# A new order of loads at the start and of work at the feed-forward entry, and an end in smaller pieces

## The diff under test

At the start, xtop (the 256 top rows) is loaded in four pieces in place of six. The constants bc come by a casting transfer from GpSimd's queue once the first piece is in, which also does away with ScalarE's cast, and idm and cpk come behind the first x tile. TensorE runs 12 matmuls on zeros before the first small products (L250) and 10 behind them. At the feed-forward entry the subtractions that make T1, T2 and T4 for the last two row tiles stand later in VectorE's list, and the down-weight loads 4 and 5 are issued at m = 2 behind the weight loads 3 to 5. In the attention phases the side work stands behind the matmuls of each step. In the last block, tiles 3 to 5 are taken in two pieces, 6 in three, 7 in four; the small sums of tiles 0 to 6 run on GpSimd, the bias on ScalarE, and the variance is folded into the logarithm; row tiles 0 and 2 and the right half of 6 are added and stored through VectorE and the sync queue, the left half of 6 by the accumulating transfer.

```diff
-    XCUT = [(0, R), (R, R + MQ), (R + MQ, D)]
+    XCUT = [(0, R), (R, D)]
     xtop_ld = {}
     for k, (lo, hi) in enumerate(XCUT):
         for jt in range(2):
             xtop_ld[(jt, k)] = pg.dma(
                 "sync", f"xt{jt}{k}", xr[:, 2 + jt, lo:hi],
                 t_xtop.ap()[jt * P:(jt + 1) * P, lo:hi])
-    bc_ld = pg.dma("scalar", "bc", stg[:, 0:2, :, :], t_bc.ap()[:, 0:2])
-    idm_ld = pg.dma("scalar", "idm", idm[:, :, :], t_idm.ap())
-    cpk_ld = pg.dma("scalar", "cpk", cpk[:, :], t_cpk.ap())
+    bc_t = pg.dma("gpsimd", "bc", bcb[:, :, :, :], t_bc.ap()[:, 0:2],
+                  [xtop_ld[(0, 0)]])
...
-    load_x(0, [xtop_ld[(0, 2)]])
+    load_x(0, [xtop_ld[(0, 1)]])
+    idm_ld = pg.dma("sync", "idm", idm[:, :, :], t_idm.ap())
+    cpk_ld = pg.dma("sync", "cpk", cpk[:, :], t_cpk.ap())
     load_x(1)
...
-    bc_t = pg.ac(lambda e: e.copy(bcb[:, :, :, :], stg[:, 0:2, :, :]), [bc_ld])
+    idle_t = pg.dv(lambda e: e.memset(att[:, NT - 1, 0:MQ], 0.0))
+    def idle(n, after):
+        for k in range(n):
+            pg.pe(lambda e: e.matmul(
+                ps[:, 3, :], att[:, NT - 1, 0:P], att[:, NT - 1, 0:MQ],
+                start=True, stop=True), after if k == 0 else (), sig=False)
+    idle(12, [idle_t, xtop_ld[(0, 0)]])
...
+    idle(10, [])
...
-            [t0_tok[(i, q)], s_tok[i], x1_tok.get(i - 2), bc_t, *amx_t])
+            [t0_tok[(i, q)], s_tok[i], x1_tok.get(i - 2), *amx_t])
...
-        if dt >= 4:
-            for out, in0, in1 in ((T1, B12, B11), (T2, B22, T1), (T4, B21, T2)):
-                bop_t[out] = pg.dv(lambda e, out=out, in0=in0, in1=in1:
-                                   e.tensor_tensor(
-                    bop[:, out, :, o:o + P], bop[:, in0, :, o:o + P],
-                    bop[:, in1, :, o:o + P], ALU.subtract),
-                    [*lnfT_t[0].values(), *lnfT_t[1].values(),
-                     bop_t.get(in1)])
         ltr_t[i] = t
+        if dt >= 4 and i < DT - 2:
+            t_sums(i)
+    def t_sums(i):
+        dt = ORD[i]
+        o = (dt % 4) * P
+        for out, in0, in1 in ((T1, B12, B11), (T2, B22, T1), (T4, B21, T2)):
+            bop_t[out] = pg.dv(lambda e, out=out, in0=in0, in1=in1:
+                               e.tensor_tensor(
+                bop[:, out, :, o:o + P], bop[:, in0, :, o:o + P],
+                bop[:, in1, :, o:o + P], ALU.subtract),
+                [*lnfT_t[0].values(), *lnfT_t[1].values(),
+                 bop_t.get(in1)])
...
         done = {t: 0 for t in ts}
         for nt in range(NT):
             score_mm(q, nt)
-            if nt % 2 == 1:
-                for f in side.get(nt // 2, ()):
-                    f()
             for t in ts:
                 i, tq, lo = t
                 if nt >= lo:
@@ -626,6 +641,9 @@
                     for k in range(done[t], upto):
                         t0_mm(i, tq, k)
                     done[t] = upto
+            if nt % 2 == 1:
+                for f in side.get(nt // 2, ()):
+                    f()
...
-    def acc_part(tt, k, bk):
-        ks = slice(k * MQ, (k + 1) * MQ)
-        acc_t[(tt, k)] = pg.dv(lambda e: e.tensor_tensor(
-            acc[:, tt, ks], acc[:, tt, ks], ps[:, bk, :], ALU.add),
-            [part_t[k], acc_t[tt]])
+    def acc_part(tt, ks, banks, name):
+        src = ps[:, banks[0]:banks[-1] + 1, :].rearrange("p a b -> p (a b)")
+        acc_t[(tt, name)] = pg.dv(lambda e: e.tensor_tensor(
+            acc[:, tt, ks], acc[:, tt, ks], src, ALU.add),
+            [part_t[banks[-1] % 4], acc_t[tt]])
+        for bk in banks:
+            tok_bank[bk] = (acc_t[(tt, name)],)
...
     norm_b_dv(last)
     norm_b_ac(last)
+    t_sums(last - 1)
     plain_post(0, 0, 0, 0, g0)
     plain_post(1, 0, 0, 1, u0)
     plain_post(0, 1, 0, 2, g1)
     plain_post(1, 1, 0, 3, u1)
     ltr(last)
+    t_sums(last)
...
-    for gi in range(DS):
+    for gi in range(4):
...
+            if m == 2:
+                for gi in range(4, DS):
+                    load_dw(gi, [spill[7], lnf_done[7]])
...
-    x1_at = {6: 0, 7: 1}
+    x1_at = {0: 0, 2: 1, 6: 2, 7: 3}
     x1_ld = {}
-    for tt in (6, 7):
-        x1_ld[tt] = pg.dma("sync", f"xo{tt}", x1r[:, x1_at[tt], :],
-                           t_y.ap()[tt * P:(tt + 1) * P, :],
+    for tt, s in x1_at.items():
+        lo = R if tt == 6 else 0
+        x1_ld[tt] = pg.dma("sync", f"xo{tt}", x1r[:, s, lo:],
+                           t_y.ap()[tt * P:(tt + 1) * P, lo:],
                            [spill[inv[tt]], w_free[NM - 1]])
...
+    def small(tt, fn, after):
+        return pg.dv(fn, after) if tt == LAST else pg.put(
+            "gpsimd", fn, after, "GP")
...
-        a = w_t[(tt, None)]
-        nm_t[tt] = pg.dv(lambda e: e.tensor_scalar_mul(
-            nmW[:, c], wsum[:, c], -1.0 / D), [a])
-        mq_t[tt] = pg.dv(lambda e: e.scalar_tensor_tensor(
-            vw[:, c], wsum[:, c], -1.0 / (D * D), wsum[:, c],
-            ALU.mult, ALU.mult), [a])
-    def variance(tt):
-        c = slice(tt, tt + 1)
-        vw_t[tt] = pg.dv(lambda e: e.scalar_tensor_tensor(
-            vw[:, c], wsq[:, c], 1.0 / D, vw[:, c], ALU.mult, ALU.add),
-            [mq_t[tt], sq_t[(tt, None)]])
+        nm_t[tt] = small(tt, lambda e: e.tensor_scalar_mul(
+            nmW[:, c], wsum[:, c], -1.0 / D), [w_t[(tt, None)]])
+        a = small(tt, lambda e: e.tensor_tensor(
+            mqW[:, c], nmW[:, c], nmW[:, c], ALU.mult), [nm_t[tt]])
+        mq_t[tt] = small(tt, lambda e: e.tensor_scalar(
+            vw[:, c], mqW[:, c], -1.0, EPS, ALU.mult, ALU.add), [a])
     def rstd(tt):
         c = slice(tt, tt + 1)
         a = pg.ac(lambda e: e.activation(
-            lnW[:, c], vw[:, c], AF.Ln, bias=eps_c[:, :]), [vw_t[tt]])
+            lnW[:, c], wsq[:, c], AF.Ln, scale=1.0 / D, bias=vw[:, c]),
+            [mq_t[tt], sq_t[(tt, None)]])
         rw_t[tt] = pg.ac(lambda e: e.activation(
             rW[:, c], lnW[:, c], AF.Exp, scale=-0.5), [a])
-    def bias(tt):
-        c = slice(tt, tt + 1)
-        bw_t[tt] = pg.dv(lambda e: e.scalar_tensor_tensor(
-            bW[:, c], nmW[:, c], rW[:, c], cN[:, c], ALU.mult, ALU.add),
-            [nm_t[tt], rw_t[tt], cn_t[inv[tt]]])
-    def normed(tt, k=None):
-        c = slice(tt, tt + 1)
-        ks = slice(0, D) if k is None else slice(k * MQ, (k + 1) * MQ)
-        nrm_t[(tt, k)] = pg.ac(lambda e: e.activation(
+        bw_t[tt] = pg.ac(lambda e: e.activation(
+            bW[:, c], nmW[:, c], AF.Identity, scale=rW[:, c],
+            bias=cN[:, c]), [nm_t[tt], rw_t[tt], cn_t[inv[tt]]])
...
-    def add_up(tt):
+    def add_up(tt, hi=D):
         pg.put("gpsimd", lambda e: e.dma_start(
-            t_y.ap()[tt * P:(tt + 1) * P, :], acc[:, tt, :],
-            accum_op=ALU.add), [nrm_t[(tt, None)], spill[inv[tt]]], "ya", 16)
-    def store(tt, lo, hi, after, sem):
+            t_y.ap()[tt * P:(tt + 1) * P, :hi], acc[:, tt, :hi],
+            accum_op=ALU.add), [nrm_t[tt], spill[inv[tt]]], "ya", 16)
...
+        n = len(PIECES[tt])
+        if tt == LAST:
+            return pg.dv(lambda e: e.reduce_sum(
+                out[:, tt:tt + 1], parts[:, tt, :], AX.X), after)
+        t = None
+        for k in range(1, n):
+            in0 = (parts[:, tt, 0:1] if k == 1 else out[:, tt:tt + 1])
+            t = small(tt, lambda e, k=k, in0=in0: e.tensor_tensor(
+                out[:, tt:tt + 1], in0, parts[:, tt, k:k + 1], ALU.add),
+                [*after, t])
+        return t
...
+    two, four = ((0, 1), (2, 3)), ((0, 0), (1, 1), (2, 2), (3, 3))
+    PIECES = {3: two, 4: two, 5: two, 6: ((0, 1), (2, 2), (3, 3)), 7: four}
...
     junk_t = [None]
-    for tt in range(DT - 2):
+    for tt in range(DT):
+        banks = (0, 1, 2, 3) if tt % 2 == 0 else (4, 5, 6, 7)
         if tt > 0:
-            banks = (0, 1, 2, 3) if tt % 2 == 0 else (4, 5, 6, 7)
-            t = down_mm(b, tt, banks, by_bank, never)
-            acc_add(b, tt, banks, t)
-        acc_t[(tt, None)] = acc_t[tt]
-        if tt >= 1:
-            variance(tt - 1)
-            rstd(tt - 1)
-        scaled(tt)
-        squares(tt)
-        means(tt)
-        if tt >= 1:
-            bias(tt - 1)
+            ends_at = [hi for lo, hi in PIECES.get(tt, ())]
+            t = down_mm(b, tt, banks, by_bank,
+                        lambda li, hc: hc in ends_at and li == BLKS[b] - 1)
+        if tt not in PIECES:
+            if tt > 0:
+                acc_add(b, tt, banks, t)
+                rstd(tt - 1)
+            whole(tt)
+            if tt > 0:
+                normed(tt - 1)
+            if tt == 2:
+                add_up(1)
+                store(0, 0, R)
+                store(0, R, D)
+            continue
+        taken(tt, 0)
+        summed(tt, 0)
+        if tt in (4, 5):
+            store(2, (tt - 4) * R, (tt - 3) * R)
+        taken(tt, 1)
+        rstd(tt - 1)
+        if tt < LAST:
             normed(tt - 1)
-            add_up(tt - 1)
-    def part(tt, k):
-        acc_part(tt, k, 4 * (tt % 2) + k)
```

(153 more changed lines are left out.)

## The program it belongs to

```python
def attn(Z):                      # Z: (4, 2048, 2048)
    X, Y = Z[:, :256, :], Z[:, 256:, :]
    U = einsum('ij,bjn->bin', B_l, X)
    W = einsum('ij,bjn->bin', C_l, X)
    att = relu(einsum('bdn,bdm->bnm', U, W)); att[:, 2047, 2047] = 0
    X_out = X + einsum('ij,bjm->bim', A_l, einsum('bdn,bnm->bdm', X, att))
    Y_out = Y + r_l * einsum('bdn,bnm->bdm', Y, att)
    return concatenate([X_out, Y_out], axis=1)
def ffn(x):                       # 2048 -> 5632 -> 2048
    g = einsum('th,ih->ti', x, gate_w) * gate_s
    u = einsum('th,ih->ti', x, up_w) * up_s
    return einsum('ti,hi->th', silu(g) * u, down_w) * down_s
x = x + layernorm(attn(layernorm(x)))
x = x + layernorm(ffn(layernorm(x)))
```

## The kernel as it stood

| | before |
|---|---|
| time, median of 3 runs | 1055.78 us (1053.21 to 1227.72) |
| the profiled execution's own time | 1055.02 us |
| its span, slowest core | 1053.5 us (cores 1049.5 to 1053.5) |
| TensorE busy | 1006.6 us (96%) |
| VectorE busy | 591.6 us (56%) |
| ScalarE busy | 289.5 us (27%) |
| GpSimd busy | 52.1 us (5%) |
| chain of waits, share of TensorE | 81% |
| mean DMA | 96 GB/s |

### Profiler output for the unedited kernel

How to read it: one execution, slowest core, us unless ns; L and a number is a source line. 1 busy time by engine, 2 the same in 40 slices (tenths; PEclk the granted TensorE clock), 3 DMA queues, 4 the chain that set the end, 5 groups by cost and what they waited for, 6 DMA issues and landing times.

```text
span 1053.5 us, 12922 instructions; the slowest of 8 cores (1049.5 to 1053.5 us)
## 1 busy us (share of the span) xinstructions
PE 1006.6 (96%) x4868; PEld 461.8 (44%) x4868; DVE 591.6 (56%) x814; ACT 289.5 (27%) x427; POOL 52.1 (5%) x98
## 2 busy tenths in 40 slices
PE   2899999999999999999999999999999999999993
PEld 0345554444444444444444444444444444444441
DVE  3656667445646555654655555654555555555577
ACT  3555666622112012111112112111112121112266
POOL 0000000100001001001001001010010010001010
PEclk9999999999999999999999999999999999999997
DMA  7602331794234625626527329229238247338479
GB/s 210 144 1 110 113 138 50 149 162 81 46 69 79 116 52 87 114 41 104 97 40 123 77 40 147 54 40 159 41 53 147 40 73 128 49 71 162 119 120 200
DMA packets 18636, 101.35 MB, mean 96 GB/s; under 512 B 2192, under 2 KB 2320, under 8 KB 9744
## 3 DMA queue, kind: packets, MB, share of 16 engines
q0 software_dynamic: 13536, 75.50, 42.0%
q1 hardware_dynamic: 4608, 24.38, 6.5%
q10 hardware_dynamic: 432, 0.64, 0.3%
HBM read 152.95 MB, written 16.78 MB: 161 GB/s over the span
## 4 chain that ended last, share of the span: by engine, by line
PE 81%; DMA 5%; DVE 5%; ACT 5%; issue 3%; POOL 0%; DVEq 0%; ACTq 0%; SPq 0%; POOLq 0%
PE ps L799 45%; PE ps L837 28%; PE ps L443 4%; DMA dwb<-dw 3%; PE ps L412 2%; DMA wr<-gu 1%; DVE xr L508 1%; ACT lc L545 1%; DMA xr<-xtop 1%; ACT lc L468 1%; ACT pc L334 1%; PE ps L732 1%; ACT bop L340 1%; DVE acc L826 0%; DVE att L426 0%
## 5 line engine op out<-in xcount | busy, mean ns | idle before, releaser
L799 PE MATMUL ps<-bop,wr 128*128 128x512 bf16 x2352 | 520.0, 379 | 1.7 <-DMA wr<-gu 1.7
L799 PEld LDWEIGHTS ps<-bop,wr 128*128 128x128 bf16 x2352 | 229.9, 98 | 279.3 <-issue 2.5
L837 PE MATMUL ps<-dwb,hdn 128*128 128x512 bf16 x1344 | 307.2, 379 | 1.0 <-DMA dwb<-dw 0.9
L852 DVE TENSOR_TENSOR acc<-acc,ps 128x2048 f32<-128x2048 f32 x70 | 160.2, 2288 | 213.2 <-PE ps L837 213.2
L837 PEld LDWEIGHTS ps<-dwb,hdn 128*128 128x128 bf16 x1344 | 131.3, 98 | 160.5 <-issue 2.9
L772 ACT COPY tmp<-ps 128x512 f32<-128x512 f32 x126 | 73.3, 582 | 347.7 <-PE ps L799 347.7
L780 DVE TENSOR_TENSOR tmp<-tmp,ps 128x512 f32<-128x512 f32 x126 | 86.5, 686 | 92.1 <-ACT tmp L772 46.0
L759 DVE TENSOR_TENSOR wr<-wr 128x1024 bf16<-128x1024 bf16 x168 | 114.2, 686 | 8.2 <-DMA wr<-gu 3.7
L443 PE MATMUL ps<-att,xT 128*128 128x512 bf16 x512 | 117.4, 379 | 0.5 <-DVE xT L341 0.5
L710 ACT ACTIVATE sg<-tmp,cpks 128x512 bf16<-128x512 f32 x63 | 45.5, 722 | 239.7 <-DVE tmp L780 239.7
L443 PEld LDWEIGHTS ps<-att,xT 128*128 128x128 bf16 x512 | 49.5, 98 | 58.2 <-issue 1.0
(11 more groups left out here) (93 smaller groups left out, 390.5 us busy)
## 6 DMA issues: line engine op xcount, KB each, us to landing
wr<-gu POOLq DMA_DIRECT2D x44, 1024.0 KB, 9.7
dwb<-dw POOLq DMA_DIRECT2D x42, 512.0 KB, 18.0
xr<-x SPq DMA_DIRECT2D x8, 1024.0 KB, 6.1
y<-xr SPq DMA_DIRECT2D x8, 1024.0 KB, 3.9
y<-acc POOLq DMA_DIRECT2D x6, 1024.0 KB, 8.8
x1r<-y SPq DMA_DIRECT2D x2, 1024.0 KB, 6.0
xr<-xtop SPq DMA_DIRECT2D x2, 512.0 KB, 9.1
xr<-xtop SPq DMA_DIRECT2D x4, 256.0 KB, 11.5
```

The lines of the kernel that those rows point to most:

```text
L799: t = pg.pe(lambda e, c=c: e.matmul(ps[:, bk, :], wr[:, m % WS, ws, c * P:(c + 1) * P], bop[:, bs, c, :], start=(k in (1, 2, 5) and c == 0 ...
L837: t = pg.pe(lambda e, gi=gi, li=li, hc=hc: e.matmul(ps[:, banks[hc], :], hdn[:, gi % HS, tt * P:(tt + 1) * P], dw_at(gi)[:, hc * MQ:(hc + ...
L852: acc_t[tt] = pg.dv(lambda e: e.tensor_tensor(dst, dst, src, ALU.add), [t, acc_t[tt]])
```

## A guess before measuring

TensorE, busy 96% of the span, was taken as the bound; start 2, entry 3 and end 4 us sum to 9 of 1055 us, giving about 1046.5 us, between 1041 and 1054.

## Measured

About level: a run takes 0.14% less time than it did.

| | before | changed |
|---|---|---|
| time, median of 20 runs | 1053.84 us | 1052.26 us |
| ratio to before, 95% interval | | 0.9986 (0.9980 to 0.9993) |
| profiled execution: time / span of the slowest core | 1055.02 / 1053.5 us | 1052.18 / 1050.6 us |
| TensorE, VectorE, ScalarE busy | 1006.6, 591.6, 289.5 us | 1005.9, 592.7, 292.6 us |
| GpSimd busy | 52.1 us | 62.3 us |

The changed kernel is faster, by 1.5 us in 1054 (0.7 to 2.1 by the interval); about 9 us were forecast. On another chip, beside the kernel before on that chip, the same changed kernel stood at 0.9975 (0.9962 to 0.9987), 2.6 us under it by that ratio. A median over all runs can hold a run with a lowered clock; the ratios here leave such runs out.

A forecast was written before the change was run, and what follows sets the result against it.

The forecast's parts named there:

- this term: End of the kernel, last block: VectorE follows TensorE by about one piece, so the last scaling starts about 4 us sooner.
- Start: Start of the kernel: idle matmuls lift the half-speed first matmuls and Xn may come earlier; taken as 2 us.
- The part on the clock: Start: idle matmuls bring the first dozen matmuls to full speed, about 2.5 us, of which evictions take back perhaps 1 us.
- The part on the input: Start: with the constants out of the loads' way, the normalised Xn may come about 1 us earlier.
- named as a risk: Start: late constants hold the ten idle matmuls and first V matmuls back by 3 us, within a 1058 us slower case.
- Entry: Feed-forward entry: waits of 1.66 us for the last row tile's transposes and 1.74 us for weights both go, 3 us.
- The scaling should then start about 4 us sooner.: End: half tiles, small sums off VectorE and half of tile 6's final sum left to the accumulating transfer save 4 us.
- GpSimd's chain of small sums lies behind tile 6 and has slack.: End, last block: the small sums moved to GpSimd were claimed to delay nothing; no size of its own.
- The last stores are unchanged behind it.: End: the last stores follow the last scaling as before, so the 4 us gain there reaches the end.
- the compute ring: End, follow-up idea: ScalarE waits for GpSimd's sums, GpSimd's transfer issue for ScalarE; sums on VectorE: scaling 2 to 4 us earlier.

## Looking back

### Why the prediction was right or wrong

The direction was right, the size was not: 9 us were forecast, 1.5 us came (2.6 us on a second chip). The main cause is the new last block. It was to end 4 us sooner behind TensorE's last matmul and ends 1.9 us later (19.8 against 17.9 us, medians of the cores). With the last block alone put back as before, and the new start and entry kept, the kernel took 1051.06 us where the kernel before took 1056.24 on the same chip, 5.2 us less; the whole changed kernel, on the two chips where it was timed, stands only 1.5 and 2.6 us under it. By the medians of the cores this term, forecast at 4 us saved, was 1.9 us lost: 5.9 of the 7.5 us that are missing.

- **Start, 2 us forecast, 1.3 measured** (first attention product, 45.91 to 44.63 us; 0.4 to 0.9 us in five profiles of kernels with the same start on other chips). The part on the clock was right: the first four large matmuls take 1.03 in place of 1.86 us, at the upper level of the clock (2.4 GHz). The part on the input was not: it was to be ready about 1 us earlier, and VectorE began on it at 15.58 us in place of 16.09 (medians of the cores), and at 16.1 to 16.3 in those five. The matmuls on zeros behind the late constants were named as a risk and did cost: on the slowest core the constants landed at 14.18 us, and ten matmuls on zeros held TensorE until 18.8 us while VectorE had begun on its input at 16.33 us.
- **Entry, 3 us forecast, about 3 measured** (to the first down product 4.3 us, of which 1.3 to 1.5 us are the start's). The forecast took away two waits, 1.66 us for the last transposes and 1.74 us for weights. Both are gone, and later loads were not held up: the middle kept its length.
- **"The scaling should then start about 4 us sooner."** This is the step that failed: it took the last normalisation, the "scaling" of the sentence, to follow VectorE. VectorE did what was forecast: its last piece stands 1.3 us behind TensorE's last matmul, before 5.1. But the last scaling went from 9.15 to 11.43 us behind the matmul, on all eight cores, because ScalarE's list sets it. ScalarE works in order: the logarithm, scale and normalisation of tile 6 stand before three of the last tile's four squares. They did so before too: from that logarithm to the last scaling it was 7.3 us before and is 7.1 now, although VectorE is far ahead, and ScalarE's own work in it grew from 5.0 to 6.1 us. And the logarithm itself comes 4.3 us behind the last matmul, where it came 1.9 us behind it.
- **"GpSimd's chain of small sums lies behind tile 6 and has slack."** It had none. ScalarE stood idle 1.57 us before tile 5's logarithm and 1.54 us before tile 6's, waiting for GpSimd; VectorE then waited 6.63 us for ScalarE. GpSimd's list holds the transfer of tile 5 before the sums of tile 6, and that transfer waits for ScalarE. With the sums of tiles 0 to 6 on VectorE the logarithm of tile 6 came 3.3 and the last scaling 10.41 us behind the last matmul. So GpSimd has 1.0 of the 2.3 us that the scaling lost. The rest is read from the traces and no run isolates it: even then the normalisation of tile 5 begins only 0.9 us before the last matmul, in place of 2.1, and three squares in place of two stand between it and that logarithm.
- **"The last stores are unchanged behind it."** Also wrong, and it bounded the end by itself. The transfer engines had been taken for 94% of the time behind the last matmul already before (slowest core). The change issued a 0.5 MB accumulating transfer 7.5 us behind the last matmul, where the last one (1 MB) had been issued 0.5 us behind it, and accumulating took 14.6 us of the engines' time there in place of 9.6. With the sums moved back to VectorE alone the end did not come sooner: 21.7 us behind the last matmul. With, besides, the last accumulating transfers cut to 64 columns it came at 17.4. With only those cut and GpSimd's sums kept it came at 18.7. So the compute ring allowed 18.7 us and the transfers took it to 19.8 to 20.5; mending the ring alone gained nothing, the transfers alone 1.1 to 1.8 us, both 2.4 to 3.1. Yet 17.4 us is only 0.5 us under the 17.9 of the kernel before: with both mended the 4 us of this term still did not come.

The Trainium skill, page "DMA: Bandwidth & Descriptors", section "Queues, rings and completion order", says that an engine takes the queues it has work for in turn, packet by packet. The traces agree: 256 KB stores of the other queue landed in 2.7 us with the accumulating traffic nearly gone and in up to 7.4 us beside it. The same skill's "GPSIMD Engine Reference", section 3.1, counts two software dispatch hops for each GpSimd instruction against VectorE's one. Here one sum on 128x1 takes 0.19 us on GpSimd at best (up to 1.05) and 0.15 us on VectorE. The 0.04 us between the two at best explain little of the waits. The trace points to the place in GpSimd's list: tile 6's last piece was there at 1030.31 us, its seven small operations took 2.5 us (1031.83 to 1034.31), and by an estimate from these, begun at once they had ended at 1032.8, when ScalarE came to the end of its squares (1032.87). No run moved the transfer in front of them alone.

### What to carry to other kernels

When a change makes one engine faster at the end of a kernel, follow the chain over the other in-order engines and add up what the transfer engines still have to do behind the last matmul. Count first how much of the end the next engine is busy by itself: ScalarE worked 5.0 of the last 7.3 us before the final scaling already in the kernel before. A small operation moved to an idle engine inherits the waits of everything before it in that engine's list, a transfer issue above all. Accumulating transfers belong early: with the late one replaced by a plain store (and the sums on VectorE in both) the end came 18.75 in place of 21.67 us behind the last matmul.

### What the runs showed of the hardware

Over the last block of the kernel before (from 985 us to the end, 68.5 us) the accumulating transfers took 53.8% of the 16 transfer engines' time for 6.29 MB, 5.9 us a MB, and plain transfers 16.9% for 4.19 MB, 2.8 us a MB. In the changed kernel (65.6 us) the accumulating ones took 48.3% for 4.72 MB, 6.7 us a MB, and the plain ones 29.5% for 6.57 MB, 2.9 us a MB.

Twelve matmuls on zeros began 0.43 us apart (512 columns at 1.2 GHz) and from 8.1 us on came at the upper level; after 4.8 us of idle time the next ten came 0.43 us apart again. The real work behind them ran at the upper level (four matmuls in 1.03 us).
